# Output projection of attention in three f32r passes; Silu for the convolution and the gate

### What is the reference?

```python
zxbcdt = u @ W_in.T                      # z: 512, xBC: 640, dt: 8
conv = conv_b                            # xBC: causal convolution, 4 taps
for k in range(D_CONV):
    conv = conv + conv_w[:, k] * xpad[:, k:k + L, :]
xBC = jax.nn.silu(conv)
...
dt = jax.nn.softplus(dt + dt_bias)
y = ssd_scan(x * dt[..., None], A * dt, B_ssm, C_ssm, block_len=CHUNK)
y = y + D_param[:, None] * x
y = rmsnorm_grouped(y * jax.nn.silu(z), norm_w, NGROUPS)
return y @ W_out.T
```

### What was edited?

The product with `wo` takes three f32r passes over high and low parts of both operands. ScalarE rounds the transposed rows to the high part, VectorE subtracts it from the bank for the low part (`gated_lo`); the weights are split once, ahead of the first group. Silu is ScalarE's own function for the convolution and for the gate, so that VectorE's products behind tanh fall away, and the halving of the weights with them. `chunk_decays` moves behind the last silu of the front. Squares go to a buffer of their own.

```diff
@@ -160,10 +160,12 @@
         adiag = nc.alloc_sbuf_tensor_at("adiag", [P, 2, NH * P], fp32, offset=base + 4 * adiag_at)
+        part("att", 2 * NH * P, split=True)
+        wos = part("att", 2, CC, DM, split=True)
+        ygTs = part("att", 2, CC * P, split=True)
         xn_a = part("att", AG, DM)
...
         hist = sb("hist", [P, CONVC, TAPS - 1])
-        TC = part("att", 2, AT)
         xc = part("att", 2, CC, AT)
@@ -633,8 +635,6 @@
                 ch.do(v.tensor_scalar(rankw[:, :], iota[:, 0:TOPK], -1.0, float(TOPK), ALU.mult, ALU.add))
-
-                ch.do(v.tensor_scalar(small[:, 0:25], small[:, 0:25], 0.5, None, ALU.mult))
                 dve.wait_ge(att_s["eu"], nth(1))
@@ -728,17 +728,6 @@
-            def conv_silu(f, q, p):
-                c = CORDER[p]
-                dve.wait_ge(S["tc"], nth(f * CONVC + (p + 1)))
-                if c < CC:
-                    v.scalar_tensor_tensor(xc[:, q, c, :], TC[:, p % 2, :], 1.0, xc[:, q, c, :], ALU.add, ALU.mult).then_inc(S["xc"], 1)
-                    return
-                ch.do(v.scalar_tensor_tensor(BTt[:, q, :], TC[0:NS, p % 2, :], 1.0, xB[0:NS, :], ALU.add, ALU.mult))
-                v.scalar_tensor_tensor(CTt[:, q, :], TC[NS:P, p % 2, :], 1.0, xB[NS:P, :], ALU.add, ALU.mult).then_inc(S["xc"], 1)
-
-
-
             def lo_of(f, q):
@@ -748,10 +737,6 @@
                 v.tensor_tensor(CBm[:, :], bank[7][:, 0:P], tri_incl, ALU.mult).then_inc(S["cbm"], 1)
-
-            def gate(k, g):
-                dve.wait_ge(S["tz"], nth(k))
-                v.scalar_tensor_tensor(Tz[:, g, :], Tz[:, g, :], 1.0, bank[1][:, :], ALU.add, ALU.mult).then_inc(S["sz"], 1)
@@ -777,8 +762,18 @@
                 dve.wait_ge(S["yadd"], nth(k))
-                dve.wait_ge(S["sz"], nth(k))
+                dve.wait_ge(S["tz"], nth(k))
                 v.tensor_tensor(y1[:, g, :], y1[:, g, :], Tz[:, g, :], ALU.mult).then_inc(S["yg"], 1)
+
+            def gated_lo(k):
+                dve.wait_ge(S["yt"], nth(k))
+                dve.wait_ge(S["ops"], nth(k - 1))
+                v.tensor_tensor(ygTs[:, LO, :], bank[2][:, :], ygTs[:, HI, :].bitcast(fp32), ALU.subtract).then_inc(S["ytl"], 1)
+
+            def output_lo():
+                dve.wait_ge(S["woh"], nth(1))
+                v.tensor_tensor(flat(wos, LO), wo[:, :, :].rearrange("p c d -> p (c d)"), flat(wos, HI).bitcast(fp32), ALU.subtract)\
+                    .then_inc(S["wol"], 1)
@@ -797,8 +792,8 @@
                 if step == 0:
-                    return ch.do(v.tensor_scalar(varc[:, 1, 0:AG], ss[:, q, :], 0.25 / DI, RMS_EPS, ALU.mult, ALU.add))
-                return rsqrt(step - 1, 1, varc[:, 1, 0:AG], varc[:, 1, AG:2 * AG], 0.5)
+                    return ch.do(v.tensor_scalar(varc[:, 1, 0:AG], ss[:, q, :], 1.0 / DI, RMS_EPS, ALU.mult, ALU.add))
+                return rsqrt(step - 1, 1, varc[:, 1, 0:AG], varc[:, 1, AG:2 * AG], 1.0)
@@ -829,8 +824,6 @@
                 norm()
-                gate(k, 0)
-                norm()
                 from_before(k, b, q, 0, norm)
@@ -844,13 +837,13 @@
                 norm()
-                gate(k + 1, 1)
                 while norm.n < norm.count:
...
                 sizes()
+                gated_lo(k)
                 from_before(k + 1, b, q, 1, sizes)
@@ -858,30 +851,29 @@
                     step_sizes(f, r)
-                    conv_silu(f, r, 0)
                     conv(f, r, 2)
...
                 if front:
-                    rest_of_front(f, r)
+                    conv(f, r, 3)
+                    gated_lo(k + 1)
+                    conv(f, r, 4)
                     scan_in(k + 2)
+                else:
+                    gated_lo(k + 1)
                 while sizes.n < sizes.count:
...
             def rest_of_front(f, q, between=None):
-                conv_silu(f, q, 1)
                 for p in (3, 4):
                     conv(f, q, p, between)
-                    conv_silu(f, q, p - 1)
-                conv_silu(f, q, 4)
-
-            FRONT = CONVC * (TAPS - 2) + SOFTPLUS + 1
+
+            FRONT = CONVC * (TAPS - 2) + SOFTPLUS
             PREV = 1 + RSQRT + 1 + AG
...
             conv(0, 0, 1, sizes)
-            conv_silu(0, 0, 0)
             while sizes.n < sizes.count:
@@ -891,6 +883,7 @@
                 last_factors()
+            output_lo()
             scan_in(1)
@@ -1051,16 +1044,19 @@
-            def conv_tanh(f, q, p):
+            def conv_silu(f, q, p):
                 c = CORDER[p]
                 act.wait_ge(S["conv"], nth(f * CONVC + (p + 1)))
-                act.wait_ge(S["xc"], nth(f * CONVC + (p - 1)))
-                s.activation(TC[:, p % 2, :], xB[:, :] if c == CC else xc[:, q, c, :], ACT.Tanh).then_inc(S["tc"], 1)
+                if c < CC:
+                    s.activation(xc[:, q, c, :], xc[:, q, c, :], ACT.Silu).then_inc(S["xc"], 1)
+                    return
+                s.activation(BTt[:, q, :], xB[0:NS, :], ACT.Silu).then_inc(S["xc"], 1)
+                s.activation(CTt[:, q, :], xB[NS:P, :], ACT.Silu).then_inc(S["xc"], 1)
...
                 act.wait_ge(S["yg"], nth(k - 2))
-                s.activation(Tz[:, g, :], bank[1][:, :], ACT.Tanh, scale=0.5).then_inc(S["tz"], 1)
+                s.activation(Tz[:, g, :], bank[1][:, :], ACT.Silu).then_inc(S["tz"], 1)
@@ -1080,8 +1076,8 @@
                 act.wait_ge(S["ytps"], nth(k))
-                act.wait_ge(S["ss"], nth(k))
-                s.activation(ygT[:, :, :].rearrange("p c t -> p (c t)"), bank[2][:, :], ACT.Copy).then_inc(S["yt"], 1)
+                act.wait_ge(S["ops"], nth(k - 1))
+                s.activation(ygTs[:, HI, :], bank[2][:, :], ACT.Copy).then_inc(S["yt"], 1)
@@ -1091,7 +1087,8 @@
                 act.wait_ge(S["yg"], nth(k))
-                s.activation(ygT[:, :, :].rearrange("p c t -> p (c t)"), y1[:, g, :], ACT.Square, accum_out=ss[:, q, g:g + 1])\
+                act.wait_ge(S["ss"], nth(k - 1))
+                s.activation(sqd[:, :], y1[:, g, :], ACT.Square, accum_out=ss[:, q, g:g + 1])\
                     .then_inc(S["ss"], 1)
@@ -1114,7 +1111,7 @@
                 if front:
-                    conv_tanh(f, r, 0)
+                    conv_silu(f, r, 0)
                     conv_in(f, r, 1)
@@ -1128,31 +1125,34 @@
                 if front:
-                    conv_tanh(f, r, 4)
+                    conv_silu(f, r, 4)
+                    chunk_decays(f, r)
                     exponents(k + 2, 0)
...
             def rest_of_front(f, q):
-                conv_tanh(f, q, 1)
-                chunk_decays(f, q)
+                conv_silu(f, q, 1)
                 conv_in(f, q, 3)
-                conv_tanh(f, q, 2)
+                conv_silu(f, q, 2)
...
                 gate(k, 0)
-                conv_tanh(f, q, 3)
+                conv_silu(f, q, 3)
...
             conv_in(0, 0, 1)
-            conv_tanh(0, 0, 0)
+            conv_silu(0, 0, 0)
             conv_in(0, 0, 2)
...
             next_gate(0, 0, 1)
-            conv_tanh(0, 0, 4)
+            conv_silu(0, 0, 4)
+            chunk_decays(0, 0)
+            act.wait_ge(prep, PREPARED + 1)
+            s.activation(flat(wos, HI), wo[:, :, :].rearrange("p c d -> p (c d)"), ACT.Copy).then_inc(S["woh"], 1)
             exponents(1, 0)
@@ -1445,7 +1445,7 @@
                 if p == 1:
-                    pe.wait_ge(S["sz"], nth(f * AG))
+                    pe.wait_ge(S["tz"], nth(f * AG))
                 mm(bank[p % 2][:, 0:AT], [m for k in range(KD) for m in split3(
@@ -1474,11 +1474,11 @@
-                pe.wait_ge(S["xc"], nth(b * CONVC + CONVC))
+                pe.wait_ge(S["xc"], nth((b + 1) * (CONVC + 1)))
                 if g:
...
                 else:
-                    pe.wait_ge(S["yt"], nth(k - 2))
+                    pe.wait_ge(S["ytl"], nth(k - 2))
                 transposes([(cols(bank[2], c), cols(xc[:, q, c, :], g)) for c in range(CC)]).then_inc(S["xps"], 1)
@@ -1512,13 +1512,14 @@
                 pe.wait_ge(S["xt"], nth(k + 1 - g))
-                pe.wait_ge(S["yt"], nth(k - 1))
+                pe.wait_ge(S["ytl"], nth(k - 1))
                 transposes([(cols(bank[2], c), cols(y1[:, g, :], c)) for c in range(CC)]).then_inc(S["ytps"], 1)
...
             def output(k):
-                pe.wait_ge(S["yt"], nth(k))
+                pe.wait_ge(S["ytl"], nth(k))
                 pe.wait_ge(S["o"], nth(k - 1))
-                mm(bank[3][:, 0:DM], [(ygT[:, c, :], wo[:, c, :]) for c in range(CC)]).then_inc(S["ops"], 1)
+                mm(bank[3][:, 0:DM], [m for c in range(CC) for m in split3(
+                    lambda w: cols(ygTs[:, w, :], c), lambda w: wos[:, w, c, :])]).then_inc(S["ops"], 1)
```

More of the change, by code:

```diff
@@ L182, in program @@
         ss = part("att", 2, AG)
-        ygT = part("att", CC, P)
+        sqd = part("att", DI)
         Lx = part("att", 2, NH, P)
@@ L227, in program @@
             "pe": ("hps", "pps", "dtps", "cums", "zps", "xps", "cbps", "segps", "ydps", "offps", "stps", "ytps", "ops"),
```

(8 more changed lines are left out.)

### Where does the old version spend its time?

The page is one execution under the profiler, slowest core; times in us unless marked ns, Lnnn a source line. Parts: engine busy times, 40 slices in busy tenths (PEclk is TensorE's granted clock), DMA queues, the critical chain, the costliest instruction groups (busy, mean ns, idle before and its releaser), DMA issues.

```text
span 782.4 us, 12147 instructions
## 1 busy us (share of the span) xinstructions
PE 683.9 (87%) x3728; PEld 550.4 (70%) x3728; DVE 604.7 (77%) x1489; ACT 302.6 (39%) x646; POOL 288.5 (37%) x208
## 2 busy tenths in 40 slices
PE   0678999999997698979787979797888999999996
PEld 0567888888887466666556656564677888888886
DVE  4998896876965958787768778878788896886942
ACT  2453424424242425253425253434354423424232
POOL 5255353633633213232322232324114463543632
PEclk9999999999998769899989889899999999999999
DMA  9001000000000000000000000000000000000000
GB/s 345 30 1 62 1 1 0 0 0 0 0 1 0 1 0 1 2 0 1 3 0 0 0 1 1 0 0 0 1 1 0 2 28 0 0 27 0 27 1 28
DMA packets 6283, 11.10 MB, mean 14 GB/s; under 512 B 736, under 2 KB 5088, under 8 KB 5856
## 3 DMA queue, kind: packets, MB, share of 16 engines
q1 hardware_dynamic: 6240, 10.62, 3.7%
HBM read 8.52 MB, written 2.10 MB: 14 GB/s over the span
## 4 chain that ended last, share of the span: by engine, by line
PE 39%; DVE 25%; issue 21%; POOL 9%; ACT 3%; SPq 1%; DVEq 1%; POOLq 0%; ACTq 0%
PE bank L1281 25%; PE bank L1379 8%; DVE work L723 6%; POOL workr L1176 6%; PE bank L1287 3%; POOL workr L1180 2%; DVE work L738 2%; PE bank L1508 2%; POOL work L1188 2%; DVE work L735 1%; DVE work L441 1%; DVE x L807 1%; PE bank L1505 1%; DVE work L778 1%; DVE work L707 1%
## 5 line engine op out<-in xcount | busy, mean ns | idle before, releaser
L1176 POOL TENSOR_TENSOR workr<-work,workr 128x512 fp32r<-128x512 f32 x64 | 88.3, 1380 | 167.0 <-ACT workr L929 167.0
L1287 PE MATMUL bank<-cst,work 128*128 128x128 f32 (+1 forms) x400 | 66.1, 290 | 54.3 <-DVE work L441 28.3
L1287 PEld LDWEIGHTS bank<-cst,work 128*128 128x128 f32 (+1 forms) x400 | 48.3, 149 | 85.7 <-issue 44.6
L1281 PE MATMUL bank<-workr,wg 128*128 (+1 forms) x384 | 105.8, 412 | 0.5 <-DVE work L559 0.5
L1379 PEld LDWEIGHTS bank<-wd,workr 128*128 128x128 f32 x768 | 99.6, 191 | 7.3 <-DVE x L600 3.0
L1379 PE MATMUL bank<-wd,workr 128*128 128x256 f32 x768 | 103.2, 284 | 0.5
L1281 PE MATMUL bank<-workr,wu 128*128 (+1 forms) x384 | 97.7, 390 | 0.0
L929 ACT ACTIVATE workr<-work 128x512 fp32r<-128x512 f32 x64 | 40.4, 631 | 136.3 <-DVE work L559 117.3
L1281 PE MATMUL bank<-workr 128*128 128x256 f32 (+2 forms) x432 | 80.6, 334 | 11.0 <-DVE workr L744 9.0
L723 DVE SCALAR_TENSOR_TENSOR work<-work,small 128x256 f32<-128x256 f32 x120 | 71.6, 597 | 15.4 <-ACT hist L1052 13.6
L1281 PEld LDWEIGHTS bank<-workr,wg 128*128 128x128 f32 x384 | 71.1, 195 | 17.5 <-issue 3.9
(11 more groups left out here) (148 smaller groups left out, 1238.2 us busy)
## 6 DMA issues: line engine op xcount, KB each, us to landing
x<-in_u SPq DMA_DIRECT2D x4, 512.0 KB, 6.9
out<-x SPq DMA_DIRECT2D x4, 512.0 KB, 2.9
work<-in_wu SPq DMA_DIRECT2D x1, 1024.0 KB, 6.2
work<-in_wg SPq DMA_DIRECT2D x1, 1024.0 KB, 8.3
work<-in_wd SPq DMA_DIRECT2D x1, 1024.0 KB, 12.3
work<-in_win SPq DMA_DIRECT2D x1, 640.0 KB, 3.5
work<-in_de SPq DMA_DIRECT2D x1, 512.0 KB, 10.1
work<-in_ue SPq DMA_DIRECT2D x1, 512.0 KB, 10.8
```

Source lines behind the costliest of these rows:

```text
L1176: gp.tensor_tensor(gus[:, LO, n % 2, :], gu[:, n % 2, :], gus[:, HI, n % 2, :].bitcast(fp32), ALU.subtract)\
L1281: last = nc.tensor.matmul(out, lhsT, rhs, start=n == 0, stop=n == len(pairs) - 1)
L1287: last = nc.tensor.transpose(o, t, ident[0:n, 0:n])
```

### What were the times without the change?

| what | value |
|---|---|
| time, median of 3 | 782.86 us (779.12 to 785.44) |
| profiled execution | 784.26 us, span 782.4 us |
| PE busy in the span | 683.9 us (87%) |
| DVE busy | 604.7 us (77%) |
| ACT busy | 302.6 us (39%) |
| POOL busy | 288.5 us (37%) |
| mean granted clock of TensorE | 0.948 |
| one `wo` product, 8 f32 matmuls of 256 columns, at 414.95 | 1.95 us |
| the same at 429.12 | 2.85 us |
| 12 f32r matmuls of 256 columns, at 418.12 | 1.67 us |

### What happened to the run time?

The edit cost 3.8% of the run time.

| | before | after |
|---|---|---|
| time, median of 4 | 783.98 us (779.12 to 785.44) | 813.34 us (809.33 to 815.98) |
| ratio | | 1.0381 (95% interval 1.0317 to 1.0446) |
| profiled span | 782.4 us | 810.9 us |

The kernel became 29.4 us slower; 803 us was predicted, with 785 to 820 as the range.

What follows compares the result with a forecast made beforehand. No engine was taken as full in attention; the order between TensorE and a nearly gapless, in-order VectorE set the pace. Terms summed to +2.9 us a pair, +20 us for seven pairs, giving 803 us, range 785 to 820.

Steps and rivals of the forecast that it cites:

- The first subtraction: Ahead of the second tile's from_before, VectorE waits for ScalarE's copy of the transposed rows; step sizes come 3.1 us later.
- Two convolution products less ahead of the second gated result: VectorE drops two convolution products of about 0.42 us each before that result, returning 0.9 us a pair.
- The second subtraction: On VectorE, behind ScalarE's copy and ahead of the pair's last convolution; costs about 1.9 us a pair.
- The turn into the next pair: Passing from one pair of tiles to the next, shorter without its gate product; returns about 1.2 us a pair.
- The 2.0 us product beside adiag: VectorE halving beside GpSimd's adiag; dropping its 2.0 us wins mostly nothing, as whatever replaces it should stand as long.
- The table loads: Silu among exponentials brings ScalarE two loads of 1.28 us a pair; counted as nothing, since ScalarE has slack there.
- Start and end of attention: Changes before the first and after the last of attention's pairs roughly cancel, adding nothing to the sum.
- The sum of the pairs: All terms within attention's pairs together: +2.9 us a pair, +20 us for seven pairs with a following front.

### Why was the prediction right, and which of its terms were off?

The main cause is the one that was forecast. The change puts a subtraction on VectorE, in order, ahead of the work of the second tile, and its input, ScalarE's copy of the transposed rows, lands late: VectorE stands 3.3 to 4.1 us ahead of it in six pairs and 6.2 us in the first, 28.4 us in all. The softplus of the step sizes, and with it GpSimd's adiag and TensorE's sums, stand behind it. With that one subtraction moved behind the step sizes, and nothing else changed, the kernel took 785.98 us instead of 813.34, no longer to be told from the 783.44 us of the kernel before on the same chip. With tanh for Silu, so that no table load was left in the pairs, it still took 805.25 us. With Silu alone and the f32 projection it took 764.37 us, faster than before; with the three passes alone, tanh and its products kept, 813.44 and 813.75 us. TensorE's mean granted clock does not tell the kernels apart either: 0.933 after the change, and 0.932 with the subtraction moved. So Silu helps, the three-pass projection costs, and more than half of its price is the place of one instruction: 27.4 of the 49.0 us between 813.34 and 764.37. The other 21.6 us were not taken apart by a run. Most of them lie between adiag and the next pair's tokens (12.82 us with the subtraction moved, 9.93 with Silu alone, 2.9 us a pair), where the second subtraction stands with 1.5 to 1.9 us of waiting, and the moved one with its 0.7 us of work.

Point by point, with a pair cut into three: from the small matmuls for the step sizes to adiag, from adiag to the next pair's transposed tokens, and from there the turn to the next small matmuls.

- The first subtraction, forecast to move the step sizes by 3.1 us a pair: right. The first stretch took 20.57 us after and 17.53 before at nearly the same granted clock (0.92 and 0.90). Over the seven pairs the means are 21.01 and 17.46. The 0.5 us beyond the 3.0 go with the clock: two of the seven pairs before ran at 1.00 and took 15.9 us, none after ran above 0.92, and one took 22.19 us, at 0.85.
- Two convolution products less ahead of the second gated result, forecast to return 0.9 us: right in that place, too small for the kernel. From the step sizes to that result VectorE took 5.6 us before and 4.6 with Silu alone. But the products behind it were on the path as well, and returned about as much again: with Silu alone the whole stretch from adiag to the next pair's tokens fell from 11.97 to 9.93 us.
- The second subtraction, forecast to cost 1.9 us: right in size. The same stretch took 11.89 us after the change and 9.93 with Silu and the f32 projection, a kernel that lacks the three passes as well. The two terms cancel, where the sum had them 1.0 us apart.
- The turn into the next pair, forecast to return 1.2 us for its dropped gate product: wrong. On average it took 9.07 us after and 9.08 before; at the same clock of 0.79, 8.1 against 8.3. The sum counted the product as if it were on the path. Behind it, VectorE waited for TensorE's product with the state, 0.27 us before in one turn and 0.91 us after, and in three of the four turns that do not hold the loop's end; a product less ahead of this wait lets it wait longer. No run took that product out by itself.
- The 2.0 us product beside adiag, said mostly not to be won: right. Before, it took 2.01 us and the three steps of a convolution behind it 3.05. After, the three steps take its place and 4.57 us, beside 4.02 us of adiag, against the 1.52 us that the same three take later. The Trainium skill, page "SBUF — State Buffer", section "Who interferes with whom", says that a VectorE instruction with two SBUF inputs contends with a GpSimd instruction that reads SBUF; the trace agrees. The subtraction, which has one input in PSUM, took 0.68 us when it was moved there, with about 0.4 us of it beside adiag.
- The table loads, counted as nothing: off. All of them together are worth 8.1 us (813.34 to 805.25 us without them), 1.9 us of it ahead of the first adiag. The load ahead of the gate is hidden: it ended at 454.85, and the gate began at 457.04, when its bank was there. Part of the 8.1 us goes with the clock: without loads three of the seven pairs ran the first stretch at 1.00 and took 18.9 to 19.2 us, the others 20.6 and more at 0.92 or less. Whether the loads cause that was not separated. The Trainium skill, page "ScalarE: Activation LUTs", section "What ACT_TABLE_LOAD costs", gives about 1283 ns for the load and about 1380 ns of drain for a switch; the trace agrees on the load, and shows no drain: an activation ended at 438.32, the load ran from 438.33 to 439.61, and the next activation began at 439.63.
- Start and end of attention, said to cancel: wrong. The start gave 1.4 us back, and from the last adiag to the end it took 5.2 us more. 1.6 us of that is one group of 12 matmuls at the start of the last feed-forward layer, 4.60 us against 3.02, at a granted clock of 0.62 against 1.00; the rest lies mostly in the last pair.

The sum of the pairs came out at +3.5 us each instead of +2.9, 24.7 us of span for seven pairs where 20 had been forecast, and the ends added 3.8 us. The direction, the place and the stand of 3 us were right; the miss of 10 us is made of the turn, the ends and the clock, less what the products returned beyond forecast. That the turn, 1.2 us too good in the sum, and the products, about 1.0 us too poor, nearly cancel is luck.

### What carries over to other kernels?

On an engine that works in order, an added instruction costs what it waits for, and the wait is paid by everything behind it: ask when its input lands and what stands behind it before counting its busy time. Here VectorE's busy time fell by 15.8 us and the kernel lost 29; moving a 0.7 us subtraction by a dozen instructions brought 27 back. The same holds for work that is taken away: ahead of a wait for something else it returns little. When a change has two parts, run each alone: here Silu alone gained 2.85% (1.9 to 3.8), and the projection hid it.

### What did the runs show of the hardware?

TensorE's granted clock in the first stretch of a pair differs from pair to pair within one run, and with it the stretch: before, 15.91 us at 1.00 (the level of 2.4 GHz throughout) and 17.53 us at 0.90, between the levels of 1.2 and 2.4 GHz, for the same 102 matmuls. Kernels must be compared there at like clocks. At 1.00 it took 15.91 us before and 18.91 with tanh for Silu in the changed kernel; at 0.90 and 0.92 it took 17.53 before and 20.57 after. Both differences are 3.0 us.

VectorE stands about 3 us ahead of its first instruction behind the end of the loop's body, waiting for nothing that the profile shows, before and after the change (in front of the normalization, 3.11 us at 390.39 and 3.10 at 470.44 before, 3.20 at 400.76 and 3.10 at 483.88 after). The distance between two adiag that holds such a turn was 41.84 us before in one case and 37.71 in the other, against 37.4 to 37.7 elsewhere, so the stand does not always lengthen the pair.
